# A decoder layer with a selective scan: skip term on VectorE, decay rows by DMA, dt's series and the turns of x moved

## What was changed

The skip term leaves TensorE: VectorE multiplies x by the skip weights into `y_off`, one tile ahead, and adds the state's part onto it head by head. The one-hot matmuls and the three bf16 parts go: VectorE copies the 32 rows of sums, a DMA writes them to DRAM, and one DMA a tile reads them back onto all partitions, into the buffer in which ScalarE then works in place. dt's series moves ahead of the attention output, the sums behind the first block of the shared expert, the turns of x between its second block and the ranks. So that the sums fit, the ranks move to another bank and the counts of the experts change places with them.

```diff
@@ SyncE
+            def spread_rows(g, tiles):
+                if tiles[0] == 0:
+                    sp.wait_ge(s_row.sem, s_row.of(g))
+                    sp.dma_start(sums_dram[g].rearrange("t h l -> (t h) l"), cum_row[:]).then_inc(row_out.sem, 16)
+                    if g:
+                        sp.wait_ge(m_y.sem, m_y.of(g - 1))
+                    sp.wait_ge(row_out.sem, row_out.of(g))
+                for t in tiles:
+                    sp.dma_start(m_s[:, t], sums_dram[g, t].unsqueeze(0).to_broadcast([P, HEADS, P])).then_inc(rows_in_m[t].sem, 16)
...
             def tail_and_front(g, f):
...
+                spread_rows(f, range(0, 1))
                 move_c(f)
+                spread_rows(f, range(1, TILES))
@@ ScalarE
                 for t in range(TILES):
+                    act.wait_ge(rows_in_m[t].sem, rows_in_m[t].of(g))
                     for half in range(2):
-                        act.wait_ge(m_rows.sem, m_rows.of(g, 2 * t + half + 1))
                         for j in range(HEADS // 2):
                             h = half * (HEADS // 2) + j
-                            ins = act.activation(m_s[:, t, h, :], DD[half][:, j * P:(j + 1) * P], ACT.Relu,
+                            ins = act.activation(m_s[:, t, h, :], m_s[:, t, h, :], ACT.Relu,
                                                  scale=-1.0, bias=cum[:, t, h:h + 1])
...
                 shared_act(g, 1)
+                rows_of_x(f)
                 conv_act(f, 4)
                 shared_act(g, 2)
-                token_major(f)
+                rows_of_b(f)
@@ VectorE
-                dve.tensor_copy(cum_parts[0:TH, :], rows).then_inc(s_parts.sem, 1)
+                dve.tensor_copy(cum_row[:], C[1][0:TH, 2 * TH:2 * TH + P]).then_inc(s_row.sem, 1)
...
-                dve.tensor_copy(cum_parts[2 * TH:3 * TH, :], cum_rest[:, 1, :]).then_inc(s_parts.sem, 1)
...
+            def skipped(g, t):
+                if g and t == 0:
+                    dve.wait_ge(t_yg.sem, t_yg.of(g - 1))
+                    dve.wait_ge(s_sumsq.sem, s_sumsq.of(g - 1))
+                dve.wait_ge(s_xs.sem, s_xs.of(g, t + 1))
+                dve.tensor_tensor(per_head(y_off[:, t, :]), per_head(xs[:, t, :]), heads(rows8_s[:, 2, :]),
+                                  ALU.mult).then_inc(s_skip.sem, 1)
...
             def scale_inter(g, t):
-                for half in range(2):
-                    mine = slice(half * HALF, (half + 1) * HALF)
-                    dve.tensor_tensor(per_head(y_off[:, t, :])[:, mine, :], half_heads(half_bank(A[half:half + 1], t % 2)),
-                                      e_cum[:, t, mine].unsqueeze(2).to_broadcast([P, HALF, HEAD]),
-                                      ALU.mult).then_inc(s_yoff.sem, 1)
+                for h in range(HEADS):
+                    mine = y_off[:, t, h * HEAD:(h + 1) * HEAD]
+                    from_state = half_bank(A[h // HALF:h // HALF + 1], t % 2)[:, h % HALF * HEAD:(h % HALF + 1) * HEAD]
+                    dve.scalar_tensor_tensor(out=mine, in0=from_state, scalar=e_cum[:, t, h:h + 1], in1=mine,
+                                             op0=ALU.mult, op1=ALU.add).then_inc(s_yoff.sem, 1)
...
             def scan(g):
                 scan_start(g)
+                skipped(g, 0)
                 for t in range(TILES):
                     masked_decay(g, t)
                     next_state(g, t)
                     scale_inter(g, t)
+                    if t + 1 < TILES:
+                        skipped(g, t + 1)
                     if t:
                         add_inter(g, t - 1)
...
             def tail_and_front(g, f):
                 attention_sums(g)
+                dt_after(f)
                 attention_out(g)
...
                 choose_max(g)
-                dt_after(f)
                 choose(g)
+                scan_in(f)
                 shared_mult(g, 0)
                 conv_taps(f, 4)
                 shared_mult(g, 1)
                 place(g)
                 shared_mult(g, 2)
-                scan_in(f)
@@ TensorE
-            def rows(g, t):
...
-                        ins = pe.matmul(DD[half][:, j * P:(j + 1) * P], pick_s[:, h, :], cum_parts[:],
-                                        start=True, stop=True)
...
-            def skip(g, t):
...
-                    pe.matmul(B[t % 2][:, c * P:(c + 1) * P], conv[:, c, t * P:(t + 1) * P],
-                              skip_diag[:, c, :], start=(c == 0), stop=False)
...
             def scan(g):
-                rows(g, 0)
                 for t in range(TILES):
                     inter(g, t)
-                    if t == 0:
-                        rows(g, 1)
                     new_state(g, t)
-                    skip(g, t)
-                    if t + 2 < TILES:
-                        rows(g, t + 2)
                     if t % 2 and g:
                         shared_out(g - 1, (t - 1, t))
                     heads_out(g, t)
...
                 shared_in(g, 0)
+                decay_sums(f)
                 shared_in(g, 1)
+                turn_x(f)
                 ranks(g)
                 shared_in(g, 2)
-                token_major(f)
-                scan_in(f)
+                turn_b(f)
+                b_times_c(f)
```

More of the change, by code:

```diff
@@ L78, in constants @@
     return c
[L81 to L85, removed]
 class Signal:
@@ L110, in decoder_layer @@
     acc = nc.dram_tensor("second_sum", (TOKENS, D), F32, kind="Internal").ap()
+    sums_dram = nc.dram_tensor("decay_sums", (GROUPS, TILES, HEADS, P), F32, kind="Internal").ap()
     rows_v = rows_dram.rearrange("(e c) w -> e c w", c=CAP)
@@ L140, in decoder_layer @@
         conv_b_s = sb("conv_b_s", [P, CB])
-        rows8_s = sb("rows8_s", [P, 2, HEADS])
+        rows8_s = sb("rows8_s", [P, 3, HEADS])
         neg_a = sb("neg_a", [P, HEADS])
-        skip_w_s = sb("skip_w_s", [P, INNER // P])
-        skip_diag = sb("skip_diag", [P, INNER // P, P])
         norm_w_s = sb("norm_w_s", [P, INNER // P])
@@ L181, in decoder_layer @@
         e_tot = sb("e_tot", [P, TILES, HALF])
-        cum_parts = sb("cum_parts", [3 * TH, P], BF16)
-        cum_mid = sb("cum_mid", [TH, P], BF16)
-        cum_rest = sb("cum_rest", [TH, 2, P])
+        cum_row = sb("cum_row", [TH, P])
         xdec = sb("xdec", [P, TILES, INNER])
@@ L256, in decoder_layer @@
         s_w_in = signal("s_w_in", 1, 16)
-        s_weights = signal("s_weights", 6, 16)
+        s_weights = signal("s_weights", 4, 16)
         s_shared = signal("s_shared", 5, 16)
@@ L300, in decoder_layer @@
         s_cum = signal("s_cum", 2)
-        s_parts = signal("s_parts", 6)
+        s_row = signal("s_row", 1)
+        row_out = signal("row_out", 1, 16)
+        rows_in_m = [signal(f"rows_in_m{t}", 1, 16) for t in range(TILES)]
         s_ecum = signal("s_ecum", 4)
-        s_diag = signal("s_diag", INNER // P)
         s_xdec = signal("s_xdec", TILES)
@@ L315, in decoder_layer @@
         s_state = signal("s_state", TILES + 1)
-        s_yoff = signal("s_yoff", 2 * TILES)
+        s_yoff = signal("s_yoff", TILES * HEADS)
+        s_skip = signal("s_skip", TILES)
         s_ysum = signal("s_ysum", TILES)
@@ L411, in rank @@
         def rank(t):
-            return C[t // 2][:, D + t % 2 * EXPERTS:D + (t % 2 + 1) * EXPERTS]
+            return C[0][:, D + t * EXPERTS:D + (t + 1) * EXPERTS]
         ALL, PAIRS = range(TILES), (range(0, 2), range(2, 4))
@@ L514, in _ @@
             sp.dma_start(w_in_s[:], w_in).then_inc(s_w_in.sem, 16)
-            for dst, src in ((pick_s, picks), (skip_w_s, skip_w), (norm_w_s, norm_w), (w_out_s, w_out), (gate_s, gate_t),
+            for dst, src in ((norm_w_s, norm_w), (w_out_s, w_out), (gate_s, gate_t),
                              (gate_b_s, gate_b)):
@@ L557, in scan @@
                     for t in range(TILES):
-                        sp.wait_ge(m_rows.sem, m_rows.of(g, 2 * t + 2))
+                        sp.wait_ge(s_decay.sem, s_decay.of(g, 2 * t + 2))
                         fill_rows(8 * t, 8 * t + 4)
@@ L565, in front @@
                 sp.wait_ge(s_blank.sem, s_blank.of(0))
+                spread_rows(g, range(0, 1))
                 move_c(g)
+                spread_rows(g, range(1, TILES))
             def tail_and_front(g, f):
@@ L904, in small_exp, with rows_of_x @@
                 act.activation(dt_u[:], dt_abs[:], ACT.Exp, scale=-1.0).then_inc(s_u.sem, 1)
-            def token_major(g):
+            def rows_of_x(g):
                 for t in range(TILES):
@@ L911, in token_major, with rows_of_b @@
                     act.activation(xs[:, t, :], DD[t % 2][:], ACT.Copy).then_inc(s_xs.sem, 1)
+            def rows_of_b(g):
                 act.wait_ge(t_b.sem, t_b.of(g))
@@ L926, in front @@
                     conv_act(g, c)
-                token_major(g)
+                rows_of_x(g)
+                rows_of_b(g)
             def scan(g):
@@ L1223, in front @@
                                       ALU.mult).then_inc(s_wout.sem, 1)
```

(90 more changed lines are left out.)

15 lines of the change are left out of this document (2 added, 13 removed).

## The program it belongs to

```python
dt = softplus(dt + dt_bias)
A = -exp(A_log)
A_cum = cumsum(dt * A)                       # within a chunk
Lmat = exp(segsum(dt * A))                   # exp(A_cum[l] - A_cum[s]) for s <= l
Y_diag = einsum('bcln,bcsn,bhcls,bcshp->bclhp', Cq, Bq, Lmat, X)   # X = xs * dt
Y_off = einsum('bcln,bchpn,bhcl->bclhp', Cq, prev_state, exp(A_cum))
y = Y_diag + Y_off + D_skip[None, None, :, None] * xs
```

## The kernel as it stood

| | before |
|---|---|
| median of 3 runs | 484.03 us (477.89 to 490.37) |
| profiled execution: its own time, its span | 475.85 us, 474.0 us |
| mean granted TensorE clock | 0.911 of full speed |
| busy: TensorE matmuls / VectorE / ScalarE / GpSimd | 406.6 / 274.6 / 214.2 / 226.3 us |
| chain that ended last: TensorE / VectorE / ScalarE | 60% / 13% / 7% |

### Profiler output for the unedited kernel

How to read it: one execution, slowest core, us unless ns; L and a number is a source line. 1 busy time by engine, 2 the same in 40 slices (tenths; PEclk the granted TensorE clock), 3 DMA queues, 4 the chain that set the end, 5 groups by cost and what they waited for, 6 DMA issues and landing times.

```text
span 474.0 us, 8112 instructions
## 1 busy us (share of the span) xinstructions
PE 406.6 (86%) x2164; PEld 284.1 (60%) x2164; DVE 274.6 (58%) x934; ACT 214.2 (45%) x579; POOL 226.3 (48%) x238
## 2 busy tenths in 40 slices
PE   0988999899899989989998988999689989999800
PEld 0346777654686755458775545788575567777600
DVE  3686646679953577896448578764636233444400
ACT  1557835574943556586264565823213103323200
POOL 3221651130344566735355375976657764553630
PEclk9996899999799989988999899799659999999955
DMA  8502370590101125010010001001920669998235
GB/s 255 175 1 70 132 268 2 186 306 12 28 1 44 57 77 179 3 25 1 1 47 2 1 5 28 0 3 47 294 76 4 161 169 284 261 279 253 71 65 114
DMA packets 37077, 47.25 MB, mean 100 GB/s; under 512 B 10183, under 2 KB 31988, under 8 KB 36560
## 3 DMA queue, kind: packets, MB, share of 16 engines
q1 hardware_dynamic: 28416, 42.38, 28.4%
q0 software_dynamic: 8624, 4.43, 5.5%
HBM read 29.07 MB, written 36.16 MB: 138 GB/s over the span
## 4 chain that ended last, share of the span: by engine, by line
PE 60%; DVE 13%; ACT 7%; issue 5%; DMA 4%; POOL 3%; SPq 3%; POOLq 0%; DVEq 0%; ACTq 0%
PE bank L1975 8%; PE bank L1782 6%; PE bank L1662 5%; PE bank L1933 4%; PE bank L1775 4%; PE bank L1675 4%; PE bank L1987 3%; PE bank L1817 3%; PE bank L1986 2%; PE bank L1635 2%; PE bank L1763 2%; PE bank L1963 2%; PE bank L1741 2%; ACT m_s L946 2%; DMA y_off<-expert_rows 2%
## 5 line engine op out<-in xcount | busy, mean ns | idle before, releaser
L716 POOL DMA_INDIRECT expert_rows<-xf,slot_i x96 | 100.6, 1048 | 34.5 <-issue 26.7
L1158 DVE SCALAR_TENSOR_TENSOR conv<-raw,conv_w_s,conv 128x512 f32<-128x512 f32 x60 | 44.7, 750 | 14.2 <-ACT conv L895 12.8
L727 POOL TENSOR_TENSOR xdec<-xdt,e_end 128x512 f32<-128x512 f32 x15 | 21.7, 1445 | 53.4 <-issue 34.2
L1675 PE MATMUL bank<-xnt,w_in_s 128*128 128x512 f32 x80 | 40.6, 648 | 1.0 <-ACT xnt L876 1.0
L946 ACT ACTIVATE m_s<-bank,cum 128x128 f32<-128x128 f32 x128 | 35.0, 398 | 8.2 <-PE bank L1741 8.0
L734 POOL TENSOR_TENSOR y_off<-y_off,zs 128x512 f32<-128x512 f32 x12 | 18.9, 1573 | 35.0 <-DVE y_off L1302 35.0
L1782 PEld LDWEIGHTS bank<-xdt,m_s 128*128 128x128 f32 x256 | 31.3, 197 | 0.3
L1782 PE MATMUL bank<-xdt,m_s 128*128 128x64 f32 x256 | 31.5, 277 | 0.0
L1817 PE MATMUL bank<-w_out_s,yg_t 128*128 128x256 f32 x128 | 29.8, 380 | 0.0
L1662 PE MATMUL bank<-w_in_s,xnt 128*128 128x512 f32 x64 | 28.5, 595 | 1.2 <-ACT zs L883 1.2
L1043 ACT ACTIVATE xdec<-bank 128x256 f32<-128x256 f32 x28 | 10.8, 385 | 41.4 <-PE bank L1963 41.3
(11 more groups left out here) (218 smaller groups left out, 903.9 us busy)
## 6 DMA issues: line engine op xcount, KB each, us to landing
m_s<-w_main SPq DMA_DIRECT2D x16, 496.0 KB, 4.0
expert_rows<-blank SPq DMA_DIRECT2D x8, 642.0 KB, 4.8
y_off<-expert_rows SPq DMA_DIRECT2D x22, 160.5 KB, 4.1
expert_rows<-blank SPq DMA_DIRECT2D x4, 802.5 KB, 9.4
raw<-w_main SPq DMA_DIRECT2D x6, 496.0 KB, 4.1
conv<-w_main SPq DMA_DIRECT2D x6, 496.0 KB, 3.4
x_s<-x SPq DMA_DIRECT2D x4, 512.0 KB, 4.6
out<-o_s SPq DMA_DIRECT2D x4, 512.0 KB, 2.9
```

Source lines behind the costliest of these rows:

```text
L716: pool.indirect_dma_start(out=rows_dram, out_offset=bass.IndirectOffsetOnAxis(ap=slot_i[:, b, t, k:k + 1], axis=0), in_=xf[:, b, t, :], in ...
L1158: dve.scalar_tensor_tensor(out=conv[:, c, :], in0=raw[:, c, j:j + GROUP], scalar=conv_w_s[:, c, j:j + 1], in1=conv[:, c, :], op0=ALU.mult, ...
L1675: ins = pe.matmul(DD[c % 2][:], w_in_s[:, k, INNER + c * P:INNER + (c + 1) * P], xnt[:, k, :], start=(k == 0), stop=(k == KD - 1))
```

## On the chip

| | before | after |
|---|---|---|
| median | 480.96 us (473.65 to 490.37, 4 runs) | 490.03 us (486.91 to 490.15, 4 runs) |
| profiled execution: its own time, its span | 475.85 us, 474.0 us | 489.96 us, 488.1 us |
| mean granted TensorE clock | 0.911 | 0.863 |

What follows compares the result with a forecast made beforehand. TensorE, busy 27.88 of 30 us, was taken to bound the second group's scan, with VectorE setting the pace after the change. Savings of 3 x 5 + 2 in scans and 3 x 1 at boundaries, about 19 off 484, gave 465 us, range 453 to 479.

Steps and rivals of the forecast that it cites:

- about 8 us a group off TensorE's path: In each group's scan: removing skip term (5.6 us) and decay-row copies (3.5 us) from TensorE shortens the path about 8 us.
- The scan's gain of 4 to 6 us a group: In each group's scan: 4 to 6 us saved, less in the last group, where VectorE also gates.
- The tile period: In the scan: VectorE, not TensorE, sets the time per tile, near 5 us instead of 6 to 7.
- VectorE's sum of about 23 us in the scan: Second group's scan: VectorE's work goes from 18.8 us, less 1.5, plus 3.8 and 2, to about 23 us.
- The multiplications by the skip weights: On VectorE in each scan: four added multiplications of x, 1.0 us each, 3.8 us in all.
- The 64-wide operations: On VectorE: eight a tile replace two of 256, about 0.15 us each, 1.2 us against 0.74, some 2 us a group.
- The rows by DMA: Decay rows, requested before the scan through two transfers in a row: the first lands before ScalarE wants it.
- dt's series, 1 to 2 us at each of three boundaries: Between router's maximum and choice: moving its 3.4 us ahead of the attention output wins 1 to 2 us per boundary.
- The condition named for a slower kernel: TensorE idles, its clock falls in the scan and rows land late: 3 us lost per scan, about 496 us; chance 0.08.

## Looking back

### Why the prediction was wrong

**The main cause.** TensorE's clock stayed at half speed for longer. The work that the change took off TensorE stood, at the start of each scan, in a time in which TensorE has to wait anyway: the heads cannot start before VectorE's first masked decay (the decays times the product of B and C, which the heads' matmuls take in) is done, 7.2 us after that product, and before the change, with all that work in between, they started after 7.6 us. With the decay rows' matmuls and the skip terms gone TensorE stood idle there for 2.6 and 3.1 us. The granted clock fell from 1.00 to 0.50 at this place before the change too, but came back sooner: the third scan ran at half clock for about 6.8 us before and 13.7 us after. The first tile's heads took 3.65 us, against 2.0 to 2.3 us before and 1.97 us at full clock. In the first group the clock stood at 0.50 when the scan began, before and after; it came back at about 52 us before and only at about 80 us after, and the heads of all four tiles paid. With matmuls put into that time whose result nothing reads (in the first group ahead of the later tiles too), and nothing else changed, the kernel took 467.8 us instead of 490.0 us, at a mean clock of 0.938 instead of 0.863: keeping the clock up gave back 22 us, more than the whole loss. Parts of the change bring the low clock too: with only the skip term moved to VectorE the kernel took 494.7 us at 0.868, and with the skip term put back on TensorE and the rest of the change kept 483.1 us at 0.888, the first tile's heads at 3.65 to 3.7 us in both. With its clock kept up the changed kernel stands at 0.983 (0.973 to 0.993) of the kernel before; but the kernel before also runs at 0.50 for a part of each scan and got no filling, so how the two would compare at one clock was not tried.

**The step that failed: about 8 us a group off TensorE's path.** The prediction read TensorE's 27.88 busy us of 30 as the path and took the durations of the removed matmuls off it. In the second group about 5.0 of their 9.1 us (rows 2.9, skip terms 2.1) stood ahead of the first heads, in the time of the wait on VectorE, so these heads came only 0.4 us sooner (7.2 against 7.6 us). And durations were taken as fixed, while the clock that sets them hung on the very work that was removed.

**The scan's gain of 4 to 6 us a group.** With the clock kept up, the scans were 0.8, 3.5, 3.4 and 1.6 us shorter than before (23.6 against 24.4, 26.5 against 30.0 and 29.9, 27.5 against 29.1), 9.3 us together where 17 were forecast: the direction was right, the size about half. The tile period, put at near 5 us, was 5.8 us in the second group, against 6.8 us before. As the change stood the scans were 6.7, 0.2, 0.4 and 4.2 us longer. That 467.8 us lies near the forecast of 465 is chance: the forecast took 19 us (its terms add up to 20) off 484, while the filled kernel's profiled span is 9.1 us shorter than that of the kernel before (464.9 against 474.0 us).

**VectorE's sum of about 23 us in the scan** was right: 23.45 us measured. The multiplications by the skip weights took 3.7 us (3.8 forecast). The 64-wide operations were mis-sized: eight on a bank and on `y_off` took 1.6 us a tile, 0.20 us each, not the 0.15 us that the prediction took from another operation, a 64-wide maximum. What the sum left out is the place: the first multiplication by the skip weights, 1.53 us, stands ahead of the first masked decay, on the way to the first heads.

**The rows by DMA** were forecast to land in time, and did: ScalarE waited 0.0 us for them. Where, in the kernel with the added matmuls, the first group's sums were made in the old, later place, ScalarE waited 5.0 us for the rows, and the kernel took 472.3 instead of 467.8 us.

**dt's series, 1 to 2 us at each of three boundaries.** This too counted a duration on one engine's chain as won on the path. The 3.4 us did leave the place between the router's maximum and its choice, but in the kernel before TensorE had waited only 0.7, 0.5 and 1.1 us in the three tails (from one scan's last heads to the next product of B and C) for what follows from the choice. The second and third tail became about 0.5 and 1 us shorter, the first about 2.5 us longer. In the kernel with the added matmuls 2.0 us of that first tail are TensorE's wait for VectorE's last sum.

**The condition named for a slower kernel** was a fall of the clock together with decay rows that land late, 496 us by both; late rows were not needed for it. Its chance of 0.08 was too low: the rows of the kernel before already showed a clock of 0.89 in the scan, hence a half-clock stretch of nearly 7 us there with all the work still in place.

### What to carry to other kernels

Before taking work off a busy TensorE, look at what ends the wait behind it: where another engine sets the next step, the removed time turns into idle time, and the granted clock may stay low for longer. Then every duration in the sum has to be read at both clocks. A cheap test of a lost clock is to put matmuls whose result nothing reads into the idle time, in the kernel before as well as after: here 25.5 us of them made the changed kernel 22 us faster, and the kernel before was not tried.

### What was not expected of the hardware

- The clock does not come back with the first matmuls. In the first group of the kernel after, matmuls are recorded in 4.00 of 4 us from 56 to 68 us at a granted clock of 0.50 (heads, states and the state's part of the output); it rose at about 80 us, in the course of a projection for the next group. In the profile's busy rows the stretch looks like full work.
- The clock fell in the kernel before without a long idle stretch: TensorE was recorded busy for 3.35 of 4 us from 208 to 212 us and for all of the next 4, at a granted clock of 0.61 and 0.54.
- The same 16 matmuls of a tile's heads took 3.64 to 3.68 us at a granted clock of 0.50 and 1.89 to 2.00 us at 1.00, nearly the factor of the two levels.
- Eight 64-wide VectorE operations from a bank took 1.61 us together, over twice the 0.74 us of the two 256-wide ones that they replace, though they also add.
- The operation that VectorE does first behind dt's multiplications of x took about 0.85 us longer than the same operation later in the scan: the multiplication by the skip weights 1.53 us against 0.68 to 0.78, and in the kernel before, where the masked decay stood there, 2.06 us against 1.21. So with the skip term back on TensorE the first heads came only about 0.65 us sooner (6.56 us after the product of B and C), not 1.5. The cause stays open.
